# A two-layer Perceiver kernel: self-attention probabilities scaled on GpSimd and transposed on TensorE, output projection reordered

### What does this kernel compute?

```python
x = x + _L0_xattn_ref(_layernorm(x), ctx_1024, ...)   # linear layer on x and on the mean of the context
x = x + _L0_attn_ref(_layernorm(x), ...)              # self-attention 0
x = x + _L0_ffn_ref(_layernorm(x), ...)               # 16 experts and a shared one
x = x + _L1_xattn_ref(_layernorm(x), ctx_1024, ...)   # cross-attention over the context
x = x + _L1_attn_ref(_layernorm(x), ...)              # self-attention 1
x = x + _L1_ffn_ref(_layernorm(x), ...)               # 8 experts

def _L0_attn_ref(x, Wqkv, bqkv, Wo, bo):              # 16 heads of 32
    qkv = x @ Wqkv.T + bqkv
    ...
    scores = jnp.einsum('bhid,bhjd->bhij', q, k) / jnp.sqrt(jnp.float32(HD))
    mask = (j <= i) & (j >= i - (W - 1))              # causal, window W = 128
    scores = jnp.where(mask, scores, -jnp.inf)
    probs = jax.nn.softmax(scores, axis=-1)
    y = jnp.einsum('bhij,bhjd->bhid', probs, v)
    ...
    return y @ Wo.T + bo
```

### What was edited?

- GpSimd multiplies the exponentials by the reciprocals in place, two heads at a time; the diagonals go away.
- TensorE transposes the scaled blocks with an identity, into four PSUM banks (4, 5, 0, 1) in place of two. The copies out of them are shared: six of sixteen on ScalarE, ten on VectorE.
- The output projection of a group comes one group after its `mix`; that of row block 0 is finished for all groups before groups 0 to 3 of row block 1 begin. VectorE adds, measures and normalises row block 0 and then row block 1.
- In layer 1 the projections' results are copied out by ScalarE, as in layer 0, and `values(0)` comes ahead of `scores(3)`, as in layer 0.
- In layer 0 the first third of the first expert's weights is converted ahead of the attention on ScalarE and GpSimd, the second third between two copies at its end.

The hunks with the names of semaphores, and those in which functions only move or vanish, are left out.

```diff
@@ -29,6 +29,8 @@
 R_L0X, R_L0V, R_L0O, R_XV, R_XO, R_AV, R_AO = range(7)
 BSLOT = [0, 1, 2, 3, 0, 1, 2]
 NPC = 32
+TURN_BANK = (4, 5, 0, 1)
+TURN_ACT = (0, 1, 9, 11, 13, 15)
 MIX = 4
 RING = 6
 
@@ -108,6 +110,13 @@
 
     n = (k + 14) // 6
     return (n, (k + 14) % 6 // 2) if k % 2 and v_tile(n) < NT else None
+
+
+def turned_by(u, n):
+
+    if n in TURN_ACT:
+        return "turn_act", len(TURN_ACT) * u + TURN_ACT.index(n) + 1
+    return "turn_dve", (16 - len(TURN_ACT)) * u + sum(m not in TURN_ACT for m in range(n + 1))
 
 
 def lo0(x, m):
@@ -138,7 +147,7 @@
         mv = sb("mv", [P, 2, 2])
         rstd = sb("rstd", [P, 2])
         half = sb("half", [P, 2])
-        bq = sb("bq", [P, NC])
+        bq = sb("bq", [P, 2, NC])
         small = sb("small", [P, 1024])
         PB = ctx.enter_context(nc.psum_tensor("PB", [P, 8, 512], F32))
         vscr = nc.dram_tensor("v_scr", (2 * NST, P, D), F32, kind="Internal").ap()
@@ -220,8 +229,7 @@
                 self.KT = A[:, 1024:2048].rearrange("p (c i) -> p c i", c=NC)
                 self.V = A[:, 2048:3072].rearrange("p (i n) -> p i n", i=2)
                 self.SM = A[:, 3072:3072 + 16 * w].rearrange("p (b s w) -> p b s w", b=4, s=4)
-                self.PT = PT.rearrange("p (b s w) -> p b s w", b=2, s=4)
-                self.DG = A[:, 9216:11264].rearrange("p (b s i q) -> p b s i q", b=2, s=4, i=2)
+                self.PT = [z.rearrange("p (s w) -> p s w", s=4) for z in PT]
                 self.ATT = A[:, 11264:12288].rearrange("p (c i) -> p c i", c=NC)
                 self.wq = W[:, 0:6144].rearrange("p (c n) -> p c n", c=NC)
                 self.wo = W[:, 6144:8192].rearrange("p (c n) -> p c n", c=NC)
@@ -232,9 +240,9 @@
         rc_a = small[:, 64:96].rearrange("p (h i) -> p h i", i=2)
         WL = RW[:, 1:3, :].rearrange("p r f -> p (r f)")
         attn = [
-            Attention(0, WA, AR, WA[:, 0:3072], C_L0Q, C_L0K, R_L0V, R_L0O, "d_wa", mask0,
+            Attention(0, WA, AR, (AR[:, 9216:10752], WA[:, 0:1536]), C_L0Q, C_L0K, R_L0V, R_L0O, "d_wa", mask0,
                       [(0, 0), (1, 0), (1, 1)], 0),
-            Attention(1, WL, AL, AL[:, 7168:9216], C_L1AQ, C_L1AK, R_AV, R_AO, "d_wl", mask1, [(0, 0), (1, 1)], 64),
+            Attention(1, WL, AL, (AL[:, 7168:8192], AL[:, 8192:9216]), C_L1AQ, C_L1AK, R_AV, R_AO, "d_wl", mask1, [(0, 0), (1, 1)], 64),
         ]
         XN0 = AR[:, 9216:10240].rearrange("p (i n) -> p i n", i=2)
         XNF = AR[:, 6144:7168].rearrange("p (i n) -> p i n", i=2)
@@ -509,19 +517,22 @@
                                          A.KT[r, c, 128 * j0:128 * (j0 + nz)], start=True, stop=True)
                     m.then_inc(S["sc_mm"], 1)
 
-                def turn(c):
-                    w.wait_ge("diag", 4 * u + c + 1)
+                def turn(c, heads=range(4)):
+                    for s in heads:
+                        n = 4 * c + s
+                        w.wait_ge("scaled", 2 * (4 * u + c) + s // 2 + 1)
+                        if n >= 4:
+                            w.wait_ge(*turned_by(u, n - 4))
+                        if TURN_BANK[n % 4] < 4:
+                            w.wait_ge("sc_max", 3 * (4 * u + 3) + 1)
+                        for z in range(A.NB):
+                            m = e.transpose(bank(TURN_BANK[n % 4], 128 * z, 128),
+                                            A.SM[:, c, s, 128 * z:128 * z + 128], ident[:, :])
+                        m.then_inc(S["turn_mm"], 1)
+
+                def mix(c):
                     for s in range(4):
-                        n = 4 * c + s
-                        if n >= 2:
-                            w.wait_ge("turn_out", 16 * u + n - 1)
-                        for z, (i, j) in enumerate(A.blocks):
-                            m = e.matmul(bank(4 + s % 2, 128 * z, 128), A.SM[:, c, s, 128 * z:128 * z + 128],
-                                         A.DG[:, c % 2, s, i, :], start=True, stop=True)
-                        m.then_inc(S["turn_mm"], 1)
-
-                def mix(c):
-                    w.wait_ge("turn_out", 16 * u + 4 * c + 4)
+                        w.wait_ge(*turned_by(u, 4 * c + s))
                     w.wait_ge("av_out", 2 * u + 2)
                     if c >= 2:
                         w.wait_ge("amix_out", 4 * u + c - 1)
@@ -530,7 +541,7 @@
                             h = 4 * c + s
                             m = e.matmul(
                                 PB[32 * s:32 * s + 32, 6 + c % 2, 128 * i:128 * i + 128],
-                                A.V[:, j, 32 * h:32 * h + 32], A.PT[:, c % 2, s, 128 * z:128 * z + 128],
+                                A.V[:, j, 32 * h:32 * h + 32], A.PT[c % 2][:, s, 128 * z:128 * z + 128],
                                 start=(z == A.rng[i][0]), stop=(z == A.rng[i][-1]), skip_group_check=True)
                     m.then_inc(S["amix_mm"], 1)
 
@@ -552,27 +563,25 @@
                     project(c, 1)
                     if c + 1 < NC:
                         project(c + 1, 0)
-                    elif u == 0:
+                    else:
                         values(0)
                     scores(c)
-                if u:
-                    values(0)
+                turn(0, (0, 1))
                 values(1)
-                turn(0)
+                turn(0, (2, 3))
                 turn(1)
                 mix(0)
+                mix(1)
                 turn(2)
-                mix(1)
-                for i in range(2):
-                    project_out(0, i)
+                project_out(0, 0)
                 turn(3)
                 mix(2)
-                for i in range(2):
-                    project_out(1, i)
+                project_out(1, 0)
                 mix(3)
-                for i in range(2):
-                    project_out(2, i)
-                    project_out(3, i)
+                for c in range(2, NC):
+                    project_out(c, 0)
+                for c in range(NC):
+                    project_out(c, 1)
 
             w.wait_ge("x_mean", 2)
             attention(attn[0])
@@ -817,6 +826,15 @@
                 if n == 11:
                     move_xt(0)
 
+            def split0(x, m):
+                r = x % 2
+                w.wait_ge(f"d_f{r}", 16 * (x // 2 + 1))
+                if x >= 2 and m < 2:
+                    w.wait_ge("f0_up", 3 * (x - 2) + 3)
+                if x >= 2 and m == 2:
+                    w.wait_ge("f0_dn", 2 * (x - 2) + 2)
+                e.activation(WS[:, r, m, 0, :], WF[:, r, m, :], ACT.Copy).then_inc(S["f0_hi"], 1)
+
             def attention(A):
                 u = A.u
 
@@ -826,16 +844,10 @@
                     if qk:
                         m = e.activation(A.KT[:, c, :], src, ACT.Identity, bias=BC[:, A.ck + c:A.ck + c + 1])
                     else:
-                        m = e.activation(A.QT[:, c, :], src, ACT.Identity, bias=bq[:, c:c + 1], scale=SCALE)
+                        m = e.activation(A.QT[:, c, :], src, ACT.Identity, bias=bq[:, u, c:c + 1], scale=SCALE)
                     m.then_inc(S["qk_out"], 1)
 
-                after = ((2, 1), (3, 0)), ((3, 1),), (), ()
-                if u == 0:
-                    w.wait_ge("d_bc", 16)
-                    w.wait_ge("bq_scaled", 1)
-                    for c, qk in ((0, 0), (0, 1), (1, 0), (1, 1), (2, 0)):
-                        project_out(c, qk)
-                for c in range(NC):
+                def exps(c):
                     w.wait_ge("sc_max", 3 * (4 * u + c) + 3)
                     for s in range(4):
                         for i in range(2):
@@ -844,9 +856,32 @@
                             m = e.activation(v, v, ACT.Exp, bias=nm_a[:, c, s, i:i + 1],
                                              accum_out=su_a[:, 4 * c + s, i:i + 1])
                     m.then_inc(S["sc_exp"], 1)
-                    if u == 0:
-                        for p in after[c]:
-                            project_out(*p)
+
+                def turned_out(n):
+                    w.wait_ge("turn_mm", 16 * u + n + 1)
+                    if n >= 8:
+                        w.wait_ge("amix_mm", 4 * u + n // 4 - 1)
+                    e.activation(A.PT[n // 4 % 2][:, n % 4, :], bank(TURN_BANK[n % 4], 0, A.W), ACT.Copy).then_inc(S["turn_act"], 1)
+
+                w.wait_ge("d_bc", 16)
+                w.wait_ge("bq_scaled", 1)
+                for c, qk in ((0, 0), (0, 1), (1, 0), (1, 1), (2, 0)):
+                    project_out(c, qk)
+                exps(0)
+                project_out(2, 1)
+                project_out(3, 0)
+                exps(1)
+                project_out(3, 1)
+                exps(2)
+                for n in TURN_ACT[0:2]:
+                    turned_out(n)
+                exps(3)
+                for n in TURN_ACT[2:4]:
+                    turned_out(n)
+                if u == 0:
+                    split0(0, 1)
+                for n in TURN_ACT[4:6]:
+                    turned_out(n)
 
```

(103 more changed lines are left out.)

### Where does the old version spend its time?

The page is one execution under the profiler, slowest core; times in us unless marked ns, Lnnn a source line. Parts: engine busy times, 40 slices in busy tenths (PEclk is TensorE's granted clock), DMA queues, the critical chain, the costliest instruction groups (busy, mean ns, idle before and its releaser), DMA issues.

```text
span 2641.8 us, 59609 instructions
## 1 busy us (share of the span) xinstructions
PE 2599.2 (98%) x21096; PEld 2196.4 (83%) x21096; DVE 1966.5 (74%) x3882; ACT 1865.9 (71%) x6834; POOL 1272.8 (48%) x2200
## 2 busy tenths in 40 slices
PE   8999999999999999999999999999999998999998
PEld 6877999888888888888888888888888885799997
DVE  8876866677778777777787777877778776655655
ACT  2214444488888888888888888888888885344553
POOL 5432111266556665566655666556566553222222
PEclk9999999999999999999999999999999999999999
DMA  9995443666666666666666666666666653545551
GB/s 390 384 348 208 180 179 144 165 165 168 167 166 167 157 157 171 166 157 158 168 162 168 158 165 158 161 169 167 157 158 167 169 127 114 194 177 188 180 189 72
DMA packets 132443, 473.33 MB, mean 179 GB/s; under 512 B 31144, under 2 KB 31272, under 8 KB 124848
## 3 DMA queue, kind: packets, MB, share of 16 engines
q1 hardware_dynamic: 124896, 456.14, 59.6%
q10 hardware_dynamic: 7248, 13.37, 1.3%
HBM read 244.47 MB, written 17.30 MB: 99 GB/s over the span
## 4 chain that ended last, share of the span: by engine, by line
PE 95%; DVE 2%; DMA 1%; ACT 1%; issue 0%; POOL 0%; SPq 0%; DVEq 0%; POOLq 0%
PE PB L635 21%; PE PB L662 15%; PE PB L670 14%; PE PB L650 14%; PE PB L738 7%; PE PB L753 7%; PE PB L597 6%; PE PB L447 5%; PE PB L610 3%; PE PB L488 1%; PE PB L519 1%; DMA AR<-in_ctx 1%; ACT EE L902 1%; PE PB L495 1%; PE PB L542 0%
## 5 line engine op out<-in xcount | busy, mean ns | idle before, releaser
L902 ACT ACTIVATE EE<-PB,small 128x256 f32<-128x256 f32 x3136 | 1445.1, 482 | 201.2 <-DVE small L1301 188.0
L1301 DVE TENSOR_REDUCE small<-PB 128x2 f32<-128x512 f32 x1568 | 1030.5, 681 | 355.1 <-PE PB L662 355.0
L902 ACT ACTIVATION_READ_ACCUMULATOR EE<-PB,small 128x1 f32 x3136 | 665.0, 212 | 0.0
L1563 POOL TENSOR_TENSOR VS<-V,small 128x128 f32<-128x128 f32 x784 | 320.5, 409 | 697.6 <-DVE small L1307 690.4
L635 PE MATMUL PB<-CTX,WKV 128*128 128x256 f32 x4704 | 623.7, 282 | 0.0
L635 PEld LDWEIGHTS PB<-CTX,WKV 128*128 128x128 f32 x4704 | 587.3, 190 | 0.1
L662 PEld LDWEIGHTS PB<-QS,STK 128*128 128x128 f32 x3136 | 468.2, 190 | 125.2 <-issue 82.1
L662 PE MATMUL PB<-QS,STK 128*128 128x256 f32 x3136 | 554.5, 288 | 8.0 <-ACT EE L902 5.8
L650 PE MATMUL PB<-WKV,CTX 128*128 128x512 f32 x1584 | 431.8, 394 | 0.8 <-DVE V L1297 0.8
L670 PE MATMUL PB<-EE,VS 128*32 128x256 f32 x6272 | 380.8, 383 | 0.0
L1578 POOL TENSOR_TENSOR KHL<-KR,KHL 128x256 fp32r<-128x256 f32 x384 | 300.2, 782 | 7.7
(11 more groups left out here) (203 smaller groups left out, 2538.7 us busy)
## 6 DMA issues: line engine op xcount, KB each, us to landing
STK<-KHL SPq DMA_DIRECT2D x1568, 128.0 KB, 2.5
RW<-in_l1f SPq DMA_DIRECT2D x32, 2048.0 KB, 8.1
AR<-in_ctx SPq DMA_DIRECT2D x49, 1024.0 KB, 8.4
RAW<-in_ctx SPq DMA_DIRECT2D x98, 512.0 KB, 3.7
WF<-in_l0f SPq DMA_DIRECT2D x17, 2304.0 KB, 8.7
V<-v_scr SPq DMA_DIRECT2D x64, 256.0 KB, 2.9
v_scr<-RAW ACTq DMA_DIRECT2D x49, 256.0 KB, 7.5
RW<-in_l1a SPq DMA_DIRECT2D x1, 4096.0 KB, 13.5
```

The costliest lines, as they stand in the source:

```text
L902: m = e.activation(EE[:, b, s, :], bank(2 * (k % 2) + half, 256 * (s % 2), 256), ACT.Exp, bias=nm[:, b, s:s + 1], accum_out=su[:, b, s:s + 1])
L1301: e.tensor_reduce(nm[:, k % RING, 2 * half:2 * half + 2], bank(2 * (k % 2) + half).rearrange("p (s i) -> p s i", s=2), axis=AX.X, op=ALU.m ...
L1563: e.tensor_tensor(VS[:, b, :].rearrange("p (s d) -> p s d", s=4), V[:, t % 4, 128 * c:128 * c + 128].rearrange("p (s d) -> p s d", s=4), r ...
```

### What were the times without the change?

| | |
|---|---|
| time, median of 3 | 2647.74 us (2646.03 to 2648.04) |
| profiled execution: its time | 2643.61 us |
| profiled execution: its span | 2641.8 us |
| busy share of the span | TensorE 98%, VectorE 74%, ScalarE 71%, GpSimd 48% |
| granted TensorE clock, mean | 0.997 |
| chain that ended last, by engine | TensorE 95%, VectorE 2%, DMA 1%, ScalarE 1% |
| diagonals on GpSimd (L1518), 1,024 elements per partition | 1.90 us each, 4 per layer |
| copy of turned probabilities on VectorE (L1075) | 0.557 us (384 wide, layer 0), 0.424 us (256 wide, layer 1) |
| conversion of a third of an expert's weights on ScalarE (L867), median | 1.483 us |

### Faster or slower?

Change in run time: -0.4%.

The changed kernel takes 2636.58 us (median of 6, 2635.32 to 2638.13) against 2647.89 us (median of 6, 2646.03 to 2650.01) before: 11.3 us less, a ratio of 0.996 with a 95% interval of 0.995 to 0.997. The profiled execution took 2638.13 us with a span of 2636.4 us. Busy shares of the span stay at 98% for TensorE, 74% for VectorE, 71% for ScalarE and 48% for GpSimd; mean granted clock 0.996.

The account below looks back on a forecast made before the run. TensorE, busy 98% of the span, was taken to bound the kernel. Net about 5 us from the first self-attention and about 9 us from the second sum to 14 us: predicted 2634 us, range 2629 to 2641.

Parts of the forecast that it names:

- The four terms of the second self-attention: Second self-attention: projection copies and values(0) order 3 us, transposes 4, PSUM copy waits 1.5, norm 1.2; about 9 us.
- Transposes instead of matmuls with a diagonal: Both self-attentions: one instruction per block, about 0.12 us against 0.243; saves some 5.5 us in the first, 4 in the second.
- Normalisation beside the projection: End of each self-attention: finishing row block 0 before row block 1 hides one normalisation, 1.2 us each.
- The conversion of the expert's weights on ScalarE: First self-attention: conversion ahead of ScalarE's first projection copy delays it to about 205.8; TensorE loses about 2.6 us.
- Projection copies on ScalarE in the second self-attention: Second self-attention: first 24 projections wait behind VectorE's copies, values(0) before scores(3) hides another wait; together about 3 us.
- Small waits and four banks: Both self-attentions: staggered mix and project_out, four banks, ScalarE copies remove waits; about 1 us first, 1.5 us second.
- GpSimd's scaling: First self-attention: 1,536 elements scaled per group, about 2.9 us; delays the last group somewhat, partly hidden behind group 2.
- All later stages shift: Stages after the edited attention parts: bound by TensorE, so they shift along with the gain; no size of their own.

### Why was the prediction right, and where it was not?

The prediction was 2634 us, 2629 to 2641, from a sum of 14 us gained; 11.3 us were measured (2636.58 after 2647.89). The direction, the range and the main cause held; the size of nearly every term did not. The four terms of the second self-attention (3, 4, 1.5 and 1.2 us) also add up to 9.7 us, where the sum took 9. That the number came within 2.6 us is in part luck. Outside the stall, the two self-attentions gained 13.0 us in the traces where the terms promised some 16.5 (7.5 and 9); the stall cost 7.4 us in the trace of the changed kernel (4.9 and 5.7 us in two variants) where the sum had 2.6. That leaves 5.6 to 8.1 us. The rest of the 11.3 us lies outside the self-attentions, where the sum had nothing, or in executions that were not traced.

**The main cause** is that TensorE turns the probabilities by transposes, one instruction per block, where before it multiplied by a diagonal, two instructions per block. With full matmuls against the identity put back in place of the transposes, and everything else left as changed, the kernel took 2645.15 us: 8.6 of the 11.3 us were gone (7.9 if each kernel is measured against the kernel before on its own chip). In the traces the transposes are worth 7.4 us (4.6 in the first self-attention, 2.8 in the second).

**Transposes instead of matmuls with a diagonal, forecast 9.5 us, 7.4 found in the traces.** TensorE's busy time for the 48 blocks of the first self-attention did halve, 11.6 to 6.3 us. But the sum took all of it as chain. In the changed kernel the chain holds 30 of the 48 transposes; over the others lie 2.8 us of VectorE's copies out of PSUM, which became the slowest part there.

**Normalisation beside the projection, forecast 1.2 us for each attention, 0.5 found.** The gap from the chain's last projection to the transposes of the next stage did shrink from 5.3 to 3.1 us. Part of the old gap, however, already had 1.7 us of TensorE's own projection of row block 1 beneath it (its last matmuls ended at 248.0 us, the chain had left TensorE at 246.3). With the old order put back, the attentions were 0.5 us longer each.

**The conversion of the expert's weights on ScalarE, forecast a loss of 2.6 us, 7.4 measured: the step that failed most.** The wait was named rightly: the load was issued at 195.11 us, landed 10.08 us later, and ScalarE stood 5.95 us before it could convert and then copy the first projection. The forecast took the shortest landing, 9.5 us, and left out that TensorE itself would start earlier (199.45 against 200.20 us), so it stood idle 4.06 us. What the sum lacked besides is the clock: behind that idle stretch the granted clock was 0.50 from 207.1 to 211.0 us and 0.84 in the seven us after. With the load issued earlier and no other edit, the first self-attention went from 52.24 to 44.86 us and the clock stayed at 1.00. The same stall in two variants that differ only behind it: 2.99 and 3.62 us of idle time cost 4.9 and 5.7 us in all. So in this trace the change gained nothing in the first self-attention (52.24 against 51.44 us before), where a stall of 4.9 us would have left 1.7 us; it gained 6.4 us in the second (43.38 against 49.82).

**Projection copies on ScalarE in the second self-attention, forecast 3 us with the new place of `values(0)`, about 1.4 found.** The first 24 projections took 7.10 us before and 7.13 us after, while the copies moved from VectorE to ScalarE, and the scores of the third group ended 16.4 us after the first projection in both kernels; so VectorE's copies were not what made them slow. Between 2214 and 2222 us the granted clock is 0.66 and 0.91 before, 0.86 and 0.71 after, following 2.7 us in which TensorE waited for the normalisation. Through the end of the values' projection the second self-attention gained 0.8 us (27.23 to 26.46), and that stretch already holds 0.6 us of transposes after the change; so it gained 1.4 us, and since it did so behind the third group's scores, the new place of `values(0)` is the likely reason. No run tested it alone.

**Small waits and four banks, forecast about 2.5 us.** What is left of the two attentions' gain, once transposes (7.4), order (1.0) and the 1.4 us are taken from the 13.0 us by which the parts outside the stall got shorter, is 3.2 us. It was found by subtraction only; no run put the two banks or VectorE's copies back. GpSimd's scaling took 3.3 us per group in the first self-attention, where 2.9 us were forecast.

**"All later stages shift" held badly.** The stage between the two self-attentions, whose matmuls no edit changed, took 1963.7 to 1969.7 us in eight traces of seven kernels. In the changed kernel's trace its part ahead of the cross-attention was 1.1 us shorter than before, with a clock of 1.00 in place of 0.66 from 252 to 257 us; two variants had a slow stretch there again. When the stall was removed by the earlier load, 4.4 of the 7.4 us reappeared there and the time fell only to 2636.05 us. Its clock fell to 0.52 from 245 to 252 us, behind a wait of 2.69 us for the normalisation. With three matmuls that nothing reads put into that wait, it was 1.00, the span fell by 3.7 us (2.3 of them ahead of the cross-attention) and the time to 2632.81 us. The Trainium skill, "TensorE: Matmul & The Clock Gate", section "HAM oscillation — how this bites in real kernels", describes this: an array that waits too long between bursts of matmuls runs the next burst at half clock. Several traces agree, with 0.50 behind 4.06 us of idle and 0.52 behind the wait of 2.69 us; but in the changed kernel a wait of 2.68 us at the same place left it at 1.00, so the idle time alone does not tell when it falls.

**What stays open.** The first two traces differ by 5.4 us, the times by 11.3. The traced execution of the kernel before was 4.3 us quicker than its median. A second trace of the kernel before is 3.3 us longer than the first, at a lower clock (0.92 against 0.96 from 2170 to 2212 us), which leaves 2.6 us; the traced execution of the changed kernel, 2638.13 us, was the slowest of its six, 1.6 us above their median. Where the others were quicker was not traced, nor why the clock near 2200 us falls in one execution and not in the next. The Trainium skill, "TensorE: Matmul & The Clock Gate", section "Part 1: The HAM clock gate", says that how many matmuls run slow at the start of a kernel differs from run to run of the same kernel. Here the two traces of the kernel before differ far behind its start, near 505 and 2200 us.

### What carries over to other kernels?

Price a wait of TensorE by its idle time and by the slow stretch behind it, and look at the granted clock right after every gap: here 4.06 us of idle cost 7.4 us, and 2.99 us cost 4.9. A second trace of an unchanged kernel shows how much of a difference comes by itself: here 3.3 us. Before an early piece of work is put at the head of an engine's in-order program, read when its data land (10.08 us after issue here), and move the load with it. When a cheaper instruction replaces another, count how much of the old one will still be on the chain once the copies beside it set the pace: here 7.4 of 9.5 us.

### What did the runs show of the hardware?

- A float32 transpose of a 128x128 block against the identity is one matmul instruction; the same product as a full matmul is two, and 48 blocks take 6.3 against 11.6 us of TensorE.
- GpSimd's product with a broadcast factor in place took 613 ns for 256 and 1,041 ns for 512 elements per partition, as the groups of the changed kernel show:

```profile
L1517 POOL TENSOR_TENSOR AR<-AR,small 128x512 f32<-128x512 f32 x8 | 8.3, 1041 | 0.0
...
L1517 POOL TENSOR_TENSOR AR<-AR,small 128x256 f32<-128x256 f32 x8 | 4.9, 613 | 16.3 <-DVE small L1085 16.3
```

- Copies of 384 elements per partition out of PSUM took 0.48 us on ScalarE and 0.55 us on VectorE.
- With three matmuls without a reader in a wait of 2.69 us, the granted clock behind it was 1.00 in place of 0.52, and the kernel was quicker by 3.2 us (2636.05 to 2632.81; 2.3 us by the distances to the kernel before on each chip).
- The same wait of 2.7 us was followed by a clock of 1.00 in one trace and of 0.52 in another.
- One kernel, traced twice: 2641.8 and 2645.1 us, with the difference outside the edited stages and a granted clock of 0.96 and 0.92 from 2170 to 2212 us.
